# Scaling exponentials on GpSimd in both attention blocks, three banks for a chunk's projections, norms spread over a group

## The chip, the cores and the metric
The kernel runs on one core of a Trainium2 chip. The metric is the device time of one execution in microseconds (us), as the median of several runs.

## What is computed
The reference is a gated transformer step in float32 on x, 64 batches of 128 tokens with 128 channels, and a context of 77 tokens with 64 channels. Only the two attention blocks matter here; each is this, with 16 heads of 32:

```python
xn, yn = _ln(x, ...), _ln(y, ...)
q, k, v = (einsum of xn, yn, yn with wq, wk, wv)
a = softmax(q k^T * D ** -0.5)
if causal: a = a * mask
x_out = x + (a v) @ li1_w + li1_b
```

The first block (a1) is causal self-attention, 128 keys, and its input goes through one more norm with gain and shift. The second (a2) attends to the context, 77 keys. The mask is applied after the softmax, so denominators sum over all keys. An MLP follows each block, then a mixture of experts; neither is touched.

## The kernel before
Both blocks are `attention` (L207), written as one program for each engine, and each engine works strictly in the order written; semaphores tie them together. A group is 4 batches, a chunk is 4 heads of one group, so a group has 4 chunks (0 to 3) and a block 16 groups, 64 chunks. PSUM has 8 banks: four for the scores of the four heads (`ps_s`), two for turned exponentials (`ps_t`), one for projections (`ps_p`), one for the weighted sums (`ps_o`).

For a chunk, TensorE makes scores, queries on partitions (`scores`, L384). VectorE takes the negated maximum of each head (`maxima`, L672); ScalarE makes four exponentials a head with it as bias and sums them by row (`exps`, L550). TensorE turns the exponentials of a head, four transpositions (`turn`, L403); VectorE takes them to SBUF, in a1 with the mask multiplied in (`take_turned`, L677). TensorE makes the weighted sums (`values`, L430); VectorE normalises or copies them (`normalise`, L701). After the fourth chunk TensorE makes the output projection of one batch a chunk (`project_out`, L448), and VectorE adds it to the residual (`residual`, L715). `scores` of the next chunk waits for all exponentials of this one (L394), because banks are shared.

The denominators enter in two ways. In a2 (`SCALED`, L223) VectorE makes the reciprocals of each head (`reciprocal`, L697), GpSimd multiplies the exponentials by them in place (`scale`, L893), and `turn` waits for that. In a1 `turn` waits for the exponentials alone; one reciprocal covers four heads (L690), GpSimd widens it to 32 columns a head (`spread`, L884), TensorE turns that (`turn_rden`, L421) into the sums' bank, ScalarE copies it to SBUF (`take_rden`, L562), and VectorE multiplies the sums by it.

The projections of the next group are spread over the chunks of this one by a table written by hand (`pieces`, L227 to L236): chunk, place, what ("z" turned input, "y" turned context, "q", "k", "v"), part, and the engine that takes the result to SBUF. A piece starts only when the piece before it has been taken, since all are in `ps_p` (L355). Places A to D are points in each engine's chunk: TensorE's in L464 (a1) and L484 (a2), ScalarE's in L575, between exponentials, VectorE's in L724 and L760.

The input of group g + 2 is normalised while group g is worked on: VectorE's statistics in chunks 0 and 2 (L745 and L747, L780 and L782), GpSimd's passes in chunks 1 to 3 (L899). In a1 `first` (L838) is five passes: the root, two for the norm, two for gain and shift.

Of the kernel before, what the change touches and what calls it, by code (L numbers as in the profile page):

```python
# [206 lines left out]
def attention(nc, d, w, name):  # L207
# [15 lines left out]
    SCALED = not self_attn  # L223

    if self_attn:  # L227
        pieces = [(0, "A", "z", 0, "act"), (0, "B", "q", 0, "act"), (0, "C", "k", 0, "act"),
# [3 lines left out]
    else:  # L232
        pieces = [(0, "A", "z", 0, "act"), (0, "B", "y", 0, "act"), (0, "C", "q", 0, "act"), (0, "D", "k", 0, "act"),
# [3 lines left out]
    piece_at = {(chunk, place): i for i, (chunk, place, *_) in enumerate(pieces)}  # L237
    NP = len(pieces)
    taken_per_group = {e: sum(p[4] == e for p in pieces) for e in ("act", "dve")}

    def taken(group, i):

        e = pieces[i][4]
        return e, group * taken_per_group[e] + sum(p[4] == e for p in pieces[:i + 1])

    with ExitStack() as ctx:
# [32 lines left out]
        rden_wide = sb("rden_wide", [P, BG, HPC, HEAD_D]) if not SCALED else None  # L279
        eT = sb("eT", [keys, 2 * HPC, TOK])  # L280
        norm = sb("norm", [P, TOK]) if not SCALED else None
# [20 lines left out]
        recip, spread_out, rden_turned, norm_done = sem("recip"), sem("spread_out"), sem("rden_turned"), sem("norm_done")  # L302
# [11 lines left out]
        def bank_of(g, i):  # L314
            return first_banks[i % len(first_banks)] if g == 0 else ps_p
# [33 lines left out]
        def _(pe):  # L349
            def piece(g, i):  # L350
# [4 lines left out]
                if g > 0:  # L355
                    eng_, n = taken(g, i - 1) if i else taken(g - 1, NP - 1)
                    pe.wait_ge(taken_sem[eng_], n)
                elif i >= len(first_banks):
                    eng_, n = taken(g, i - len(first_banks))
                    pe.wait_ge(taken_sem[eng_], n)  # L360
# [9 lines left out]
                elif what == "q":  # L370
                    if c == 0:
                        pe.wait_ge(taken_act, taken(g, 0)[1])
                    last = nc.tensor.matmul(bank[:, :], aw.wq[:, bcols(c)], zT[:, :], start=True, stop=True)  # L373
                elif what == "k":
                    if c == 0 and not self_attn:
                        pe.wait_ge(taken_act, taken(g, 1)[1])
# [37 lines left out]
            def sums_left(n):  # L414

                if n > 0:
                    pe.wait_ge(oT_done, n)
                if n >= HC:
                    pe.wait_ge(xo_done, n - HC + 1)

            def turn_rden(n):  # L421

                pe.wait_ge(spread_out, n + 1)
                sums_left(n)
                for b in range(BG):
                    wide = rden_wide[:, b, :, :].rearrange("p h d -> p (h d)")
                    last = nc.tensor.transpose(ps_o[:, bcols(b)], wide, w.ident[:, :])
                last.then_inc(rden_turned, 1)

            def values(n):  # L430
# [5 lines left out]
                if SCALED:  # L436
                    sums_left(n)
                else:
                    pe.wait_ge(norm_done, n + 1)
# [18 lines left out]
            def place(n, where):  # L458
                g, c = divmod(n, HC)
                i = piece_at.get((c, where))  # L460
                if i is not None and exists(g + 1):
                    piece(g + 1, i)

            def chunk(n):  # L464

                place(n, "A")
                if n > 0:
                    turn(n - 1, HPC - 1)
                if n > 1:
                    values(n - 2)  # L470
                turn(n, 0)
                place(n, "B")
                if n > HC:
                    project_out(n - HC - 1)
                turn(n, 1)
                place(n, "C")
                turn(n, 2)
                place(n, "D")
                if n > 0:
                    turn_rden(n - 1)  # L480
                if n + 1 < CHUNKS:
                    scores(n + 1)
# [1344 lines left out]
```

## Time and profile before

| | us |
|---|---|
| median of 3 runs | 1992.44 |
| lowest, highest | 1985.88, 1994.24 |
| profiled execution, its own time | 1991.56 |
| its span, first to last instruction | 1989.8 |
| mean granted TensorE clock, share of full speed | 0.943 |

The first block works from about 57 to 640 us, the second from about 804 to 1370; the two MLPs, the routing and the experts fill the rest. In the profile, PE is TensorE's matmuls, PEld its weight loads, DVE VectorE, ACT ScalarE, POOL GpSimd. Float32 products of 128x512 appear as two matmuls each. Names such as `a_ps_t` stand for both blocks. An instruction's idle time is that of its engine just before it, and the releaser is what ended it.

### The profile page before, as it was taken

The page shows a single profiled execution, that of the slowest core. Times are in us where ns is not written, and L with a number is a line of the kernel's source. Part 1 is how long each engine was busy: PE and PEld are TensorE (multiplying, and loading weights), DVE is VectorE, ACT ScalarE, POOL GpSimd, SP SyncE. Part 2 cuts the span into 40 slices and gives each one's busy share as a digit, 9 for nine tenths or more (in the row PEclk, how much of TensorE's full clock was granted, in tenths as well). Part 3 has the DMA queues.
Part 4 walks back from the last instruction along what each step waited for, and adds up shares of the span by engine and source line. Part 5 has one row for each costly group of instructions (what it writes and reads, how often), then busy time and mean ns, then how long its engine had stood idle before and what let it go on. Part 6 is the DMA issues. An engine that isn't in the chain of part 4 may idle for free. (4 is left out here: it accounts for less than half of the span.)

```text
span 1989.8 us, 50304 instructions
## 1 busy us (share of the span) xinstructions
PE 1686.4 (85%) x16824; PEld 1271.5 (64%) x16824; DVE 1354.1 (68%) x3874; ACT 1243.5 (62%) x5495; POOL 925.7 (47%) x1003
## 2 busy tenths in 40 slices
PE   3699999999997896799999999996998059999970
PEld 2366666767666665366666666665776059999970
DVE  1488888888876676377877777776675525676651
ACT  0488888888886442477777777774454036666650
POOL 3434334343310466455555555533222377775526
PEclk9899999999999998699999999999999569999995
DMA  3000000004300000000000000003100023434322
GB/s 85 12 7 13 7 7 12 7 13 131 89 2 2 1 1 4 4 5 3 5 4 3 5 3 5 2 2 105 30 28 22 19 86 118 119 112 124 103 85 80
DMA packets 111277, 72.91 MB, mean 37 GB/s; under 512 B 18208, under 2 KB 104224, under 8 KB 111072
## 3 DMA queue, kind: packets, MB, share of 16 engines
q1 hardware_dynamic: 97552, 46.92, 8.3%
q0 software_dynamic: 9824, 21.78, 3.7%
q8 instruction: 116, 1.90, 0.4%
q10 hardware_dynamic: 3696, 1.58, 0.3%
q14 instruction: 89, 0.73, 0.1%
HBM read 36.68 MB, written 33.55 MB: 35 GB/s over the span
## 5 line engine op out<-in xcount | busy, mean ns | idle before, releaser
L557 ACT ACTIVATE a_e<-a_ps_s,a_nmax 128x128 f32<-128x128 f32 (+1 forms) x2048 | 680.2, 376 | 173.3 <-DVE a_nmax L675 172.9
L557 ACT ACTIVATION_READ_ACCUMULATOR a_e<-a_ps_s,a_nmax 128x1 f32 x2048 | 485.4, 237 | 0.0
L411 PEld LDWEIGHTS a_ps_t<-ident,a_e 128*128 128x128 f32 (+1 forms) x2048 | 237.8, 146 | 201.6 <-issue 81.0
L675 DVE TENSOR_REDUCE a_nmax<-a_ps_s 128x4 f32<-128x512 f32 (+1 forms) x512 | 278.5, 576 | 107.5 <-PE a_ps_s L398 107.5
L411 PE MATMUL a_ps_t<-ident,a_e 128*128 128x128 f32 (+1 forms) x2048 | 312.4, 281 | 28.5 <-POOL a_e L897 17.6
L897 POOL TENSOR_TENSOR a_e<-a_e,a_rden 128x308 f32<-128x308 f32 x256 | 179.3, 701 | 245.0 <-DVE a_rden L699 243.6
L1648 ACT ACTIVATE moe_h<-moe_ps_h,moe_w 128x128 f32<-128x128 f32 x640 | 183.1, 369 | 99.7 <-PE moe_ps_h L1602 98.6
L688 DVE COPY a_eT<-a_ps_t 77x512 f32<-77x512 f32 x256 | 169.1, 679 | 66.1 <-PE a_ps_t L411 65.8
L684 DVE TENSOR_TENSOR a_eT<-a_ps_t,later 128x512 f32<-128x512 f32 x256 | 173.7, 679 | 31.7 <-PE a_ps_t L411 27.1
L1602 PE MATMUL moe_ps_h<-moe_xT,moe_w 128*128 128x128 f32 x1280 | 171.3, 277 | 5.5 <-ACT moe_xT L1638 4.0
L1525 POOL DMA_INDIRECT moe_back<-y_slots,slot x128 | 125.6, 981 | 104.3 <-DMA y_slots<-moe_y 38.7
L398 PEld LDWEIGHTS a_ps_s<-a_k,a_q 32*128 32x128 f32 x4096 | 129.8, 188 | 63.7 <-issue 59.8
L1614 PE MATMUL moe_ps_y<-moe_w,moe_h 128*128 128x128 f32 x1280 | 170.0, 276 | 0.3 <-ACT moe_h L1648 0.3
L398 PE MATMUL a_ps_s<-a_k,a_q 32*128 32x128 f32 (+1 forms) x4096 | 149.3, 282 | 23.7 <-ACT a_e L557 19.6
L1511 POOL DMA_INDIRECT x_slots<-xo,slot x128 | 130.1, 1017 | 73.4 <-issue 38.7
L1602 PEld LDWEIGHTS moe_ps_h<-moe_xT,moe_w 128*128 128x128 f32 x1280 | 157.2, 193 | 6.7 <-ACT moe_xT L1638 4.9
L1614 PEld LDWEIGHTS moe_ps_y<-moe_w,moe_h 128*128 128x128 f32 x1280 | 156.6, 193 | 0.5 <-ACT moe_h L1648 0.5
L373 PE MATMUL a_ps_p<-a_zT,a_wq 128*128 128x512 f32 x244 | 140.7, 660 | 0.1
L454 PEld LDWEIGHTS a_ps_o<-a_li,a_oT 128*128 128x128 f32 x960 | 120.8, 191 | 30.9 <-DVE a_oT L712 19.4
L443 PE MATMUL a_ps_o<-a_eT,a_v 128*32 128x128 f32 (+1 forms) x4096 | 138.4, 276 | 1.3 <-ACT a_norm L567 0.8
L454 PE MATMUL a_ps_o<-a_li,a_oT 128*128 128x128 f32 x960 | 127.3, 275 | 2.9 <-DVE a_oT L712 2.1
L891 POOL COPY a_rden_wide<-a_rden 128x512 f32<-128x512 f32 x64 | 39.3, 614 | 193.0 <-DVE a_rden L695 193.0
(222 smaller groups left out, 2961.7 us busy)
## 6 DMA issues: line engine op xcount, KB each, us to landing
x_slots<-zeros SPq DMA_DIRECT2D x4, 2560.0 KB, 21.1
moe_x<-x_slots SPq DMA_DIRECT2D x160, 64.0 KB
y_slots<-moe_y SPq DMA_DIRECT2D x160, 64.0 KB
a_xin<-in_x SPq DMA_DIRECT2D x16, 256.0 KB, 2.8
a2m_xin<-in_x SPq DMA_DIRECT2D x16, 256.0 KB, 3.2
out<-xr POOLq DMA_DIRECT2D x8, 512.0 KB, 4.7
w<-in_W SPq DMA_DIRECT2D x1, 2048.0 KB, 8.2
w<-in_W SPq DMA_DIRECT2D x8, 256.0 KB, 4.2
```

What stands on the lines that cost most here:

```text
L373: last = nc.tensor.matmul(bank[:, :], aw.wq[:, bcols(c)], zT[:, :], start=True, stop=True)
L398: last = nc.tensor.matmul(ps_s[j][:, bcols(b, WIDE)], q[g % 2][head_rows(j), c, bcols(b)], k[g % 2][head_rows(j), at:at + WIDE], start=Tru ...
L411: last = nc.tensor.transpose(ps_t[j % 2][0:keys, bcols(b)], e[:, j, b, :], w.ident[:, :])
L454: last = nc.tensor.matmul(bank[:, bcols(b)], oT[g % 2][:, c, bcols(b)], aw.li1[:, c, :], start=(c == 0), stop=(c == HC - 1))
L557: last = nc.scalar.activation(e[:, j, b, :], ps_s[j][:, b * WIDE:b * WIDE + keys], ACT.Exp, bias=nmax[:, j, b:b + 1], accum_out=den[:, n % ...
L675: nc.vector.tensor_reduce(nmax[:, j, :], s, axis=AX.X, op=ALU.max, negate=True).then_inc(maxed, 1)
L684: nc.vector.tensor_tensor(dst.rearrange("t (b s) -> t b s", s=SEQ), ps_t[j % 2][:, :].rearrange("t (b s) -> t b s", s=SEQ), over_batches(w ...
L688: nc.vector.tensor_copy(dst, ps_t[j % 2][0:keys, :]).then_inc(turned_out, 1)
L897: nc.gpsimd.tensor_tensor(e[:, j, :, :], e[:, j, :, :], by, ALU.mult).then_inc(e_scaled, 1)
L1602: last = nc.tensor.matmul(ps_h[p][:, f * P:(f + 1) * P], w1[k][:, f * P:(f + 1) * P], xT[p][:, :], start=True, stop=True)
L1614: last = nc.tensor.matmul(ps_y[k][:, 0:C], h[p][:, f, :], w2[k][:, f * C:(f + 1) * C], start=(f == 0), stop=(f == FC - 1))
L1648: last = nc.scalar.activation(h[p][:, f, :], ps_h[p][:, f * P:(f + 1) * P], ACT.Relu, bias=w1[k][:, FF + f:FF + f + 1])
```

## The change
Both blocks now use one order. Exponentials are scaled by GpSimd before they are turned in a1 too; the widened reciprocals, their turning, their copy and the multiplication by them are gone, and the sums are only copied. The pieces have new places: "z" and "y" of a group come in chunk 3 of the group two before it (written as chunk -1), "q" of a chunk one chunk earlier than it was, and each place has a bank: B and C in `ps_p`, E in `ps_o`, D in `ps_t[0]`. ScalarE takes E, C and D after the last exponential of a chunk, only B between exponentials. The output projection moves from `ps_o` to `ps_p`, to a place ahead of `values`, one chunk later. VectorE's statistics move to chunks 1 (second norm) and 3 (first norm, of group g + 3); GpSimd's passes are split over chunks 0 to 3, with gain and shift (`affine`) on their own in chunk 1.

```diff
 
-    SCALED = not self_attn
-
...
-        pieces = [(0, "A", "z", 0, "act"), (0, "B", "q", 0, "act"), (0, "C", "k", 0, "act"),
-                  (1, "A", "q", 1, "act"), (1, "B", "v", 0, "dve"), (1, "C", "k", 1, "act"), (1, "D", "v", 1, "dve"),
-                  (2, "A", "q", 2, "act"), (2, "B", "v", 2, "dve"), (2, "C", "k", 2, "act"),
-                  (3, "A", "q", 3, "act"), (3, "B", "v", 3, "dve"), (3, "C", "k", 3, "act")]
-    else:
-        pieces = [(0, "A", "z", 0, "act"), (0, "B", "y", 0, "act"), (0, "C", "q", 0, "act"), (0, "D", "k", 0, "act"),
-                  (1, "A", "q", 1, "act"), (1, "B", "v", 0, "dve"), (1, "C", "k", 1, "act"), (1, "D", "v", 1, "dve"),
-                  (2, "A", "q", 2, "act"), (2, "B", "v", 2, "dve"), (2, "C", "k", 2, "act"),
-                  (3, "A", "q", 3, "act"), (3, "B", "v", 3, "dve"), (3, "C", "k", 3, "act")]
+
+    pieces = [(-1, "C", "z", 0, "act")]
+    if not self_attn:
+        pieces += [(-1, "D", "y", 0, "act")]
+    pieces += [(0, "B", "q", 0, "act"), (0, "E", "k", 0, "act"), (0, "C", "q", 1, "act"),
+               (1, "B", "v", 0, "dve"), (1, "E", "k", 1, "act"), (1, "C", "q", 2, "act"), (1, "D", "v", 1, "dve"),
+               (2, "B", "v", 2, "dve"), (2, "E", "k", 2, "act"), (2, "C", "q", 3, "act"),
+               (3, "B", "v", 3, "dve"), (3, "E", "k", 3, "act")]
     piece_at = {(chunk, place): i for i, (chunk, place, *_) in enumerate(pieces)}
     NP = len(pieces)
+    Z = 0
+    Y = 0 if self_attn else 1
     taken_per_group = {e: sum(p[4] == e for p in pieces) for e in ("act", "dve")}
 
     def taken(group, i):
 
         e = pieces[i][4]
         return e, group * taken_per_group[e] + sum(p[4] == e for p in pieces[:i + 1])
+
+    def piece_in(n, where):
+
+        g, c = divmod(n, HC)
+        for k, chunk in ((g + 1, c), (g + 2, c - HC)):
+            if (chunk, where) in piece_at and k < G:
+                return k, piece_at[chunk, where]
+        return None
...
-            return first_banks[i % len(first_banks)] if g == 0 else ps_p
+            if g == 0:
+                return first_banks[i % len(first_banks)]
+            return {"B": ps_p, "C": ps_p, "E": ps_o, "D": ps_t[0]}[pieces[i][1]]
 
...
-                if g > 0:
-                    eng_, n = taken(g, i - 1) if i else taken(g - 1, NP - 1)
-                    pe.wait_ge(taken_sem[eng_], n)
-                elif i >= len(first_banks):
...
-                pe.wait_ge(e_scaled if SCALED else exped, i + 1)
-
+                pe.wait_ge(e_scaled, i + 1)
                 if i > 1:
                     pe.wait_ge(turned_out, i - 1)
+                if j == 2:
+                    wait_taken(n, "D")
...
+            def wait_taken(n, where):
+
+                found = piece_in(n, where)
+                if found:
+                    eng_, count = taken(*found)
+                    pe.wait_ge(taken_sem[eng_], count)
 
             def values(n):
 
...
-                else:
-                    pe.wait_ge(norm_done, n + 1)
+                if n > 0:
+                    pe.wait_ge(oT_done, n)
+                wait_taken(n + 1, "E")
                 for b in range(BG):
                     for j in range(HPC):
                         h = c * HPC + j
...
-                bank = ps_s[b] if g == G - 1 else ps_o
-                pe.wait_ge(oT_done, min(m + HC, CHUNKS))
+                bank = ps_s[b] if g == G - 1 else ps_p
+                pe.wait_ge(oT_done, (g + 1) * HC)
+                if g < G - 1:
+                    wait_taken(m + HC + 1, "C")
...
+                found = piece_in(n, where)
+                if not found:
+                    return
+                if where == "B":
+
+                    if n > HC + 1:
+                        pe.wait_ge(xo_done, n - HC - 1)
+                    else:
+                        wait_taken(n - 1, "C")
+                elif where == "C":
+                    wait_taken(n, "B")
+                elif where == "D" and n >= 0:
+                    pe.wait_ge(turned_out, n * HPC + 1)
+                elif where == "E" and n > 1:
+                    pe.wait_ge(oT_done, n - 1)
+                piece(*found)
...
-            def chunk_scaled(n):
-
-                place(n, "A")
                 if n > 0:
                     turn(n - 1, 2)
                     turn(n - 1, 3)
+                if n > HC + 1:
+                    project_out(n - HC - 2)
                 if n > 1:
                     values(n - 2)
                 place(n, "B")
+                place(n, "E")
                 turn(n, 0)
-                if n > HC:
-                    project_out(n - HC - 1)
                 place(n, "C")
                 turn(n, 1)
                 place(n, "D")
...
             def chunk(n):
                 exps(n, 0)
-                place(n, "A")
                 exps(n, 1)
                 place(n, "B")
                 exps(n, 2)
-
-                fourth = (n % HC, "D") in piece_at
-                if fourth:
-                    place(n, "C")
                 exps(n, 3)
-                place(n, "D" if fourth else "C")
-                if n > 0 and not SCALED:
-                    take_rden(n - 1)
+                place(n, "E")
+                place(n, "C")
+                place(n, "D")
...
                 if n > 0:
                     reciprocal(n - 1, 3)
-                    for j in range(3):
-                        maxima(n, j)
+                    maxima(n, 0)
+                    maxima(n, 1)
                     take_turned(n - 1, 2)
+                    maxima(n, 2)
+                if n > HC + 1:
+                    residual(n - HC - 2)
+                if n > 0:
                     take_turned(n - 1, 3)
                 reciprocal(n, 0)
                 if n > 1:
                     normalise(n - 2)
                 if n > 0:
                     maxima(n, 3)
+                reciprocal(n, 1)
                 place(n, "B")
-                reciprocal(n, 1)
                 take_turned(n, 0)
-                if n > HC:
-                    residual(n - HC - 1)
                 reciprocal(n, 2)
-                if ahead and c == 0:
-                    first_stats(g + 2, g % 2)
-                if ahead and c == 2:
+                if c == 1 and g + 2 < G:
                     second_stats(g + 2, g % 2)
+                if c == 3 and g + 3 < G:
+                    first_stats(g + 3, (g + 3) % 2)
                 take_turned(n, 1)
-                if ahead and c == 0:
-                    first_aggr(g + 2)
-                    first_var(g + 2)
-                if ahead and c == 2:
+                if c == 1 and g + 2 < G:
                     second_aggr(g + 2)
                     second_var(g + 2)
+                if c == 3 and g + 3 < G:
+                    first_aggr(g + 3)
+                    first_var(g + 3)
                 place(n, "D")
...
+            for i in range(NP):
+                take_v(0, i, 0)
+            first_norm(1)
+            second_norm(1)
+            first_norm(2)
...
-                if SCALED and n > 0:
+                if n > 0:
                     scale(n - 1, 3)
-                if exists(g + 2):
-                    if c == 1:
+                if g + 2 < G:
+                    if c == 0:
                         first(g + 2, g % 2)
+                    elif c == 1 and self_attn:
+                        affine(g + 2)
                     elif c == 2:
+                        second(g + 2, g % 2)
+                    elif c == 3:
                         residuals(g + 2)
-                    elif c == 3:
-                        second(g + 2, g % 2)
-                if n > 0 and not SCALED:
-                    spread(n - 1)
-                if SCALED:
-                    for j in range(3):
-                        scale(n, j)
+                for j in range(3):
+                    scale(n, j)
```

## Rows read from the trace of the kernel before

**Rows 1.** Windows, first block: length, busy (count) of PE, PEld, DVE, ACT, POOL; clock; DMA.
```profile
200.00:250.00 50.00, 48.73 (x583) 35.09 (x584) 42.34 (x99) 42.85 (x203) 17.73 (x19) 1.00 0.03 7
```

**Rows 2.** ScalarE's timeline, first block: start us, us, instruction, [idle before, releaser].
```profile
306.97 0.37 ACT L557 ACTIVATE a_e<-a_ps_s,a_nmax 128x128 f32<-128x128 f32 x1 [1.21 <-DVE a_nmax L675]
...
323.59 0.37 ACT L557 ACTIVATE a_e<-a_ps_s,a_nmax 128x128 f32<-128x128 f32 x1 [0.96 <-DVE a_nmax L675]
...
324.98 0.61 ACT L534 ACTIVATE a_zT<-a_ps_p 128x512 f32<-128x512 f32 x1
...
332.40 0.37 ACT L557 ACTIVATE a_e<-a_ps_s,a_nmax 128x128 f32<-128x128 f32 x1 [0.97 <-DVE a_nmax L675]
...
342.04 0.37 ACT L557 ACTIVATE a_e<-a_ps_s,a_nmax 128x128 f32<-128x128 f32 x1 [1.21 <-DVE a_nmax L675]
```

**Rows 3.** ScalarE's timeline, one group of the second block.
```profile
1005.78 0.33 ACT L557 ACTIVATE a_e<-a_ps_s,a_nmax 128x77 f32<-128x77 f32 x1 [1.37 <-DVE a_nmax L675]
...
1006.99 0.70 ACT L543 ACTIVATE a_q<-a_ps_p,a_bq 128x512 f32<-128x512 f32 x1
...
1039.76 0.33 ACT L557 ACTIVATE a_e<-a_ps_s,a_nmax 128x77 f32<-128x77 f32 x1 [1.37 <-DVE a_nmax L675]
```

**Rows 4.** ScalarE's timeline, last group of the first and of the second block.
```profile
611.92 0.37 ACT L557 ACTIVATE a_e<-a_ps_s,a_nmax 128x128 f32<-128x128 f32 x1 [1.54 <-DVE a_nmax L675]
...
619.65 0.37 ACT L557 ACTIVATE a_e<-a_ps_s,a_nmax 128x128 f32<-128x128 f32 x1 [1.54 <-DVE a_nmax L675]
...
1344.93 0.33 ACT L557 ACTIVATE a_e<-a_ps_s,a_nmax 128x77 f32<-128x77 f32 x1 [1.77 <-DVE a_nmax L675]
...
1351.73 0.33 ACT L557 ACTIVATE a_e<-a_ps_s,a_nmax 128x77 f32<-128x77 f32 x1 [1.78 <-DVE a_nmax L675]
```

**Rows 5.** TensorE's timeline, one chunk of the first block.
```profile
313.40 1.17 PE L398 MATMUL a_ps_s<-a_k,a_q 32*128 32x128 f32 x32
...
315.99 1.08 PE L443 MATMUL a_ps_o<-a_eT,a_v 128*32 128x128 f32 x32
317.00 0.66 PE L411 MATMUL a_ps_t<-ident,a_e 128*128 128x128 f32 x4
...
318.39 1.05 PE L454 MATMUL a_ps_o<-a_li,a_oT 128*128 128x128 f32 x8
319.28 0.60 PE L411 MATMUL a_ps_t<-ident,a_e 128*128 128x128 f32 x4
```

**Rows 6.** VectorE by line and shape, 150 to 550 us, then 870 to 1290 us: count | busy, mean ns.
```profile
L684 DVE TENSOR_TENSOR a_eT<-a_ps_t,later 128x512 f32<-128x512 f32 x183 | 124.3, 679 | 15.4 <-PE a_ps_t L411 12.4
...
L688 DVE COPY a_eT<-a_ps_t 77x512 f32<-77x512 f32 x197 | 130.0, 679 | 44.2 <-PE a_ps_t L411 44.2
L675 DVE TENSOR_REDUCE a_nmax<-a_ps_s 128x4 f32<-128x308 f32 x196 | 83.7, 469 | 23.0 <-PE a_ps_s L398 23.0
...
L699 DVE RECIPROCAL a_rden<-a_den 128x4 f32<-128x4 f32 x196 | 32.8, 167 | 6.1 <-ACT a_e L557 6.1
```

**Rows 7.** VectorE's timeline, merged runs, first and second block.
```profile
306.25 1.29 DVE L675 TENSOR_REDUCE a_nmax<-a_ps_s 128x4 f32<-128x512 f32 x2 [0.83 <-PE a_ps_s L398]
...
1001.78 0.84 DVE L613 BATCH_NORM_STATS2 a_st<-xr 128x6 f32<-128x128 f32 x4
...
1003.13 0.37 DVE L622 BATCH_NORM_AGGREGATE a_mv<-a_st 128x2 f32<-128x6 f32 x4
```

**Rows 8.** GpSimd by line and shape, 150 to 550 us, then 870 to 1290 us.
```profile
L869 POOL TENSOR_TENSOR xr<-a_x,a_li3b 128x512 f32<-128x512 f32 x12 | 15.3, 1279 | 0.0
...
L833 POOL TENSOR_TENSOR a_xhat<-a_xhat,a_rstd 128x512 f32<-128x512 f32 x12 | 12.5, 1042 | 1.7
L848 POOL TENSOR_TENSOR a_rstd<-a_veps,minus_half 128x4 f32<-128x4 f32 x12 | 12.1, 1008 | 67.6 <-DVE a_veps L629 67.6
...
L897 POOL TENSOR_TENSOR a_e<-a_e,a_rden 128x308 f32<-128x308 f32 x196 | 137.3, 701 | 185.0 <-DVE a_rden L699 184.1
```

**Rows 9.** Windows again: four us of the second block.
```profile
868.00:872.00 4.00, 4.00 (x39) 2.67 (x40) 2.41 (x6) 3.78 (x22) 2.57 (x3) 0.58 0.01 4
```

More of the change, by code:

```diff
@@ L301, in attention @@
         turned, turned_out = sem("turned"), sem("turned_out")
[L302 removed]
+        recip = sem("recip")
         e_scaled = sem("e_scaled")
@@ L508, in _ @@
             pe.wait_ge(taken_dve, taken_per_group["dve"])
+            for where in "CD":
+                place(-1, where)
             for n in range(CHUNKS):
-                if SCALED:
-                    chunk_scaled(n)
-                else:
-                    chunk(n)
-            if SCALED:
-                turn(CHUNKS - 1, 2)
+                chunk(n)
+            turn(CHUNKS - 1, 2)
             turn(CHUNKS - 1, 3)
+            project_out(CHUNKS - HC - 2)
             values(CHUNKS - 2)
+            pe.wait_ge(xo_done, CHUNKS - HC - 1)
             project_out(CHUNKS - HC - 1)
-            if not SCALED:
-                turn_rden(CHUNKS - 1)
             values(CHUNKS - 1)
@@ L560, in exps @@
                 last.then_inc(exped, 1)
-            def take_rden(n):
-                act.wait_ge(rden_turned, n + 1)
-                if n:
-                    act.wait_ge(oT_done, n)
-                nc.scalar.activation(norm[:, :], ps_o[:, :], ACT.Copy).then_inc(norm_done, 1)
             def place(n, where):
-                g, c = divmod(n, HC)
-                i = piece_at.get((c, where))
-                if i is not None and exists(g + 1):
-                    take(g + 1, i, (g + 1) % 2)
+                found = piece_in(n, where)
+                if found:
+                    take(*found, found[0] % 2)
             def chunk(n):
                 exps(n, 0)
-                place(n, "A")
                 exps(n, 1)
@@ L596, in _ @@
                     take(0, i, 0)
-            for where in "ABCD":
-                place(0, where)
+            for n, where in ((-1, "C"), (-1, "D"), (0, "B"), (0, "E"), (0, "C"), (0, "D")):
+                place(n, where)
             for n in range(1, CHUNKS):
                 chunk(n)
-            if not SCALED:
-                take_rden(CHUNKS - 1)
         @block.vector
@@ L666, in place @@
             def place(n, where):
-                g, c = divmod(n, HC)
-                i = piece_at.get((c, where))
-                if i is not None and exists(g + 1):
-                    take_v(g + 1, i, (g + 1) % 2)
+                found = piece_in(n, where)
+                if found:
+                    take_v(*found, found[0] % 2)
             def maxima(n, j):
@@ L784, in chunk_scaled, with first_norm @@
                 take_turned(n, 1)
-                if ahead and c == 0:
-                    first_aggr(g + 2)
-                    first_var(g + 2)
-                if ahead and c == 2:
+                if c == 1 and g + 2 < G:
                     second_aggr(g + 2)
                     second_var(g + 2)
+                if c == 3 and g + 3 < G:
+                    first_aggr(g + 3)
+                    first_var(g + 3)
                 place(n, "D")
-            for g in range(2):
-                first_stats(g, g)
+            def first_norm(g):
+                first_stats(g, g % 2)
@@ L795, in _, with second_norm @@
                 first_aggr(g)
                 first_var(g)
-                second_stats(g, g)
+            def second_norm(g):
+                second_stats(g, g % 2)
                 second_aggr(g)
                 second_var(g)
-                if g == 0:
-                    for j in range(HPC):
-                        maxima(0, j)
-                    for i in range(NP):
-                        take_v(0, i, 0)
-            for n in range(CHUNKS):
-                if SCALED:
-                    chunk_scaled(n)
-                else:
-                    chunk(n)
@@ L810, in _ @@
-            if SCALED:
-                reciprocal(CHUNKS - 1, 3)
-                take_turned(CHUNKS - 1, 2)
+            first_norm(0)
+            second_norm(0)
+            for j in range(HPC):
+                maxima(0, j)
+            for i in range(NP):
[3 more added lines that the diff above has]
+            first_norm(2)
+            for n in range(CHUNKS):
+                chunk(n)
+            reciprocal(CHUNKS - 1, 3)
+            take_turned(CHUNKS - 1, 2)
@@ L813, in _ @@
+            residual(CHUNKS - HC - 2)
             take_turned(CHUNKS - 1, 3)
-            if not SCALED:
-                reciprocals(CHUNKS - 1)
             normalise(CHUNKS - 2)
@@ L921, in _ @@
                 first(g, g)
+                if self_attn:
+                    affine(g)
                 second(g, g)
@@ L925, in _ @@
                 chunk(n)
-            if SCALED:
-                scale(CHUNKS - 1, 3)
-            else:
-                spread(CHUNKS - 1)
+            scale(CHUNKS - 1, 3)
             pool.wait_ge(res_done, G)
```

124 lines of the change are left out of this document (19 added, 105 removed).

## Prediction
> Times are in us. A group is four batches, a chunk is four heads of a group, chunks 0 to 3 make a group, and each attention block has 16 groups. T is the moment at which TensorE starts a chunk's scores.
>
> **What bounds the kernel now.** The chain of waits that ended last lies wholly in the expert stage, which is not touched, so I read the two blocks by windows, then engine by engine. In 50 us of the first block TensorE is busy 48.7, ScalarE 42.9, VectorE 42.3, GpSimd 17.7, at full clock [rows 1]. That looks like a TensorE bound, but a busy TensorE includes pipeline tails, so I looked for the loop. On ScalarE the first exponential of each chunk is the one that waits, for VectorE's maximum, and the pattern repeats: from 306.97 to 342.04 a group takes 35.07, of which chunks 2 and 3 take 16.62, chunk 0 8.81, chunk 1 9.64 [rows 2]. In the second block a group takes 33.98 [rows 3]. Where no projections are left, in the last group, a chunk takes 7.73 and 6.80 [rows 4]. That is the bare loop: exponentials done, scores, first maximum, exponentials again. Four exponentials take 1.39 in the first block (from 323.59 to the tile taken at 324.98) and 1.21 in the second [rows 2, 3], so 5.5 and 4.8 of the loop are exponentials and 2.2 and 2.0 the hand-over. Projections taken between exponentials make up the rest. So the room is (35.07 - 4 x 7.73) = 4.2 a group in the first block and (33.98 - 4 x 6.80) = 6.8 in the second, 15 groups each: 165 us if all of it went.
>
> **The prices.** TensorE, start to start: values 1.01, the output projection 0.89, a turn with a projection behind it 1.39, scores with a projection and a turn 2.59 [rows 5]. A projection streams 2 x 512 columns, the output projection 8 x 128, the same; so a projection is 0.9, a turn 0.5, scores 1.2. VectorE: a pass of 128x512 is 0.68, a maximum in the second block 0.47, a small reciprocal 0.17 [rows 6]; behind each other passes start 0.6 apart (two in 1.29), four statistics are 0.84, four aggregates 0.37 [rows 7]; with the variance 0.55 follow the statistics. GpSimd: a normalising pass 1.04, a root 1.01, an affine or residual pass 1.28, a scaling in the second block 0.70 [rows 8]. The first block's scaling is not in the trace; it has the form of the normalising pass (in place, broadcast factor, 128x512), so I take 1.05. Its bounds are 0.70 and 1.28, the nearest other rows. Hand-overs between engines take 0.04 to 0.2.
>
> **The change part by part.** Taken away in the first block, per chunk: the turning of the widened reciprocals (0.5 of TensorE, a turn's price), ScalarE's copy of them (0.6, as the tile of that size at 324.98 [rows 2], in the hand-over, where it costs nothing), one GpSimd copy. Added: three reciprocals on VectorE (0.1 to 0.17 each) and four scalings, 4.2, on GpSimd. With norms of 11.3 a group (3.1, 2.6, 3.1, 2.5), GpSimd is then full for 28 to 29 of 35: not the bound, but each scaling now stands between exponentials and turn.
> In both blocks key and query takes move behind the last exponential, into the hand-over; two takes there (0.6 to 0.7 each) fit in 2.2, so they are free. The exception is chunk 0, whose query 0 stays between the second and third pair of takes and now is projected only after both old turns, the output projection and the values. Banks: query, value and output projection alternate in one, keys wait in the sums' bank for the normalising copy, which a projection of 0.9 covers. Norm statistics move to chunks 1 and 3 on VectorE, just ahead of the last take of turned exponentials, and their aggregates stand ahead of the next chunk's first work. No DMA is added; the input load that waits for a group's normalised rows is let go a chunk earlier, and nothing waits for it.
>
> I walk one group of the first block, each step behind its slowest input.
> Chunk 3: VectorE's last take of the chunk before ends at T+0.8, because its turn directly precedes the scores. Reciprocal 3 ends 0.9, its scaling 2.05, the turn starts 2.2, output projection 2.65, values 3.55, their copy ends 5.4, the fourth maximum 6.0, reciprocal 1 6.1, the value taken 6.65; turn 0 at 6.35, the group-ahead transposition 6.8, scaling 1 7.2, turn 1 7.3, next scores 7.8. VectorE has reciprocal 2, statistics (0.84), last take, aggregates (0.55) behind it and reaches reciprocal 3 only 2.0 after those scores.
> Chunk 0: reciprocal 2.0, scaling 3.1, turn 3.25, output projection 3.7, values 4.6, query 5.6 to 6.65. ScalarE has had nothing since about 5.3; it takes the query until 7.25, then two times four exponentials until 10.0, hand-over 0.3: 10.3, against 8.81 now [rows 2].
> Chunk 1: VectorE has caught up, TensorE is the bound: scores 1.2, four turns 2.0, output 0.9, values 1.0, four projections 3.6, 0.2 lost at waits: 8.9. The second value and the aggregates leave reciprocal 3 late by 1.3.
> Chunk 2: reciprocal 1.3, scaling 2.4, turn 2.6, output 3.05, values 4.0, copy ends 5.75, fourth maximum 6.35, value taken 7.05, query 7.45, turn 1 8.3, scores 8.8.
> Sum 7.8 + 10.3 + 8.9 + 8.8 = 35.8 against 35.07: 15 x 0.7 = +11.
> The second block walked alike, with maxima 0.47, scalings 0.70, exponentials 1.21 and a key projection of 0.6 (an estimate, 308 of 512 columns): chunk 3 7.7 (its reciprocal then late by 1.5), chunk 0 9.3, chunk 1 8.35, chunk 2 8.0, together 33.35 against 33.98: 15 x -0.6 = -9.
> Ends: GpSimd now puts one norm (3.1) ahead of the first scaling in each block, about +3 each; the first block's last group goes at about 8.0 instead of 7.73 a chunk (reciprocal 1 stands behind the fourth maximum, then 1.05 of scaling) and its last scaling follows the last exponentials, +2. Sum: 11 - 9 + 6 + 2 = **+10** on the profiled execution's 1991.56, which lies 0.9 under the median shown: 2002.
>
> With a first-block scaling of 0.70 or 1.28, chunks 3, 0 and 2 move by about 0.35 down or 0.25 up: -16 or +11.
>
> What GpSimd costs VectorE: in the second block the take of 512 columns is 0.68 beside scalings, in the first 0.68 without any [rows 6], so I charge nothing. The Trainium skill (Perfetto Trace Analysis, Optimizing Scalar/DVE Operations) says that these two engines share an SBUF read port, so that moving work between them might not help. By that rule a scaling of 1.05 would hold VectorE as long; it is the last rival.
>
> **The rivals.**
> *VectorE is not late* (faster). If its passes overlap better, or the statistics fit into the wait for turn 1, reciprocal 3 comes at 0.9 in every chunk. The first block then goes at 7.8 + 9.4 + 8.9 + 8.2 = 34.3, the second at 7.6 + 8.65 + 8.3 + 7.7 = 32.25: 15 x (-0.8 - 1.7) + 8 = -29: 1962. For it: VectorE has 7 to 8 of work in chunks of over 8, and the room above is real. Against: the statistics stand ahead of a take whose turn ends only at the next scores.
> *The clock falls* (slower). In the second block one stretch of 4 us ran at 0.58, between the two levels of 1.2 and 2.4 GHz, just after a chunk 0 in which TensorE had waited [rows 9]; that costs 4 x 0.42 = 1.7. The first block's window stands at 1.00 [rows 1]. After the change TensorE waits in chunk 0 of both blocks, for ScalarE, for over 1 us. It decides from about every second group on: 15 x 1.7 = +25, 2026; in each group +51. The Trainium skill (TensorE: Matmul & The Clock Gate, A second HAM failure mode: psum-queue depth-cycling) says that short pauses between groups of matmuls that go round PSUM banks make the clock swing. The trace agrees for the second block, where few such stretches occur, not for the first.
> *The shared port* (slower, and far). VectorE's slack of about 1.5 a chunk would be eaten by 4.2 of scalings: 64 x 2.7 = +170, 2170. The equal takes [rows 6] speak against it.
> That the change does not what it says is hardly possible: the turned reciprocals are gone from the code. That the banks bring nothing is part of the forecast: a projection's bank is free before TensorE comes to it.
>
> **How the numbers follow.** About 0.5%, 10 us, is what a measurement can tell here. Forecast 0.5, spread by 12 around 2002, so half of it within 0.5% and nearly half above (0.26 same, 0.22 slower, 0.02 faster). VectorE not late 0.27, spread by 15 (0.23 faster, 0.04 same). Clock 0.2 (slower). Port 0.03 (slower). Together 0.25 faster, 0.30 same, 0.45 slower. The range goes from 1962, the faster rival's middle, to 2032, the clock falling in somewhat more than half of the groups; it holds the scaling's bounds, 1986 and 2013. The forecast's own range is 1990 to 2014.
>
> **What would show it.** Right: chunk 0 is the longest in both blocks, with ScalarE idle about 1 ahead of the query's take; GpSimd's scaling in the first block at 1.05; VectorE's reciprocal 3 coming 1.5 to 2 after the scores at chunk 0; chunks 1 shorter than now; no late maxima in the last group. Wrong: a group of the first block under 34.5, or chunk 0 under 9.4 (then ScalarE does not wait for the query); granted clock under 0.97 over a block (then the clock rival); 128x512 takes above 0.7 (then the port).

## The result, and the profile after

The changed kernel takes 1983.38 us, the median of 12 runs (1981.77 to 1987.28), against 1992.60 of 12 runs of the kernel before: ratio 0.9958 (0.9950 to 0.9967). That is a gain of 9 us where 10 of loss were forecast: inside the range, within 0.5% of no change, on the other side of it. The profiled execution took 1982.9 with a span of 1981.2 at a mean granted clock of 0.940.

First the loop. TensorE's timeline of the kernel after, the scores of one group of the first block and of one of the second (start, duration; the brackets give the wait ahead and who ended it):

```profile
359.53 1.17 PE L399 MATMUL a_ps_s<-a_k,a_q 32*128 32x128 f32 x32
...
369.89 1.17 PE L399 MATMUL a_ps_s<-a_k,a_q 32*128 32x128 f32 x32 [1.05 <-ACT a_e L540]
...
378.70 1.17 PE L399 MATMUL a_ps_s<-a_k,a_q 32*128 32x128 f32 x32
...
387.28 1.17 PE L399 MATMUL a_ps_s<-a_k,a_q 32*128 32x128 f32 x32
...
395.10 1.17 PE L399 MATMUL a_ps_s<-a_k,a_q 32*128 32x128 f32 x32
...
1031.22 1.13 PE L399 MATMUL a_ps_s<-a_k,a_q 32*128 32x77 f32 x32
...
1040.66 1.13 PE L399 MATMUL a_ps_s<-a_k,a_q 32*128 32x77 f32 x32 [0.72 <-ACT a_e L540]
...
1064.44 1.13 PE L399 MATMUL a_ps_s<-a_k,a_q 32*128 32x77 f32 x32
```

Chunk 0 is the longest of both blocks, 10.36 and 9.44, and only the scores behind it waited: for ScalarE. ScalarE's timeline, the query's take in these two chunks:

```profile
366.26 0.69 ACT L526 ACTIVATE a_q<-a_ps_p,a_bq 128x512 f32<-128x512 f32 x1 [1.31 <-PE a_ps_p L374]
...
1037.38 0.69 ACT L526 ACTIVATE a_q<-a_ps_p,a_bq 128x512 f32<-128x512 f32 x1 [1.53 <-PE a_ps_p L374]
```

Why the query is late stands on VectorE's timeline around the first of them:

```profile
359.35 0.17 DVE L659 RECIPROCAL a_rden<-a_den 128x4 f32<-128x4 f32 x1
359.44 0.84 DVE L581 BATCH_NORM_STATS2 a_st<-a_xin 128x6 f32<-128x128 f32 x4
360.19 0.67 DVE L651 TENSOR_TENSOR a_eT<-a_ps_t,later 128x512 f32<-128x512 f32 x1
360.79 0.37 DVE L590 BATCH_NORM_AGGREGATE a_mv<-a_st 128x2 f32<-128x6 f32 x4
361.19 0.17 DVE L597 TENSOR_SCALAR a_veps<-a_mv 128x4 f32<-128x4 f32 x1
361.26 0.17 DVE L659 RECIPROCAL a_rden<-a_den 128x4 f32<-128x4 f32 x1
361.35 1.26 DVE L642 TENSOR_REDUCE a_nmax<-a_ps_s 128x4 f32<-128x512 f32 x2
```

The reciprocal at 361.26 is number 3 of the chunk before. It comes 1.73 after the scores at 359.53, behind statistics, the last take and aggregates. The last scaling follows at 361.52, turn 3 at 362.61, output projection and values behind it, the query projection at 365.10.

GpSimd by line and shape, the scalings of the first block and of the second; and windows, 50 us of the first block, which answer to [rows 1]:

```profile
L812 POOL TENSOR_TENSOR a_e<-a_e,a_rden 128x512 f32<-128x512 f32 x180 | 186.4, 1041 | 85.5 <-DVE a_rden L659 85.5
...
L812 POOL TENSOR_TENSOR a_e<-a_e,a_rden 128x308 f32<-128x308 f32 x188 | 131.7, 701 | 167.0 <-DVE a_rden L659 165.9
```

```profile
200.00:250.00 50.00, 45.87 (x558) 31.57 (x557) 42.55 (x111) 38.99 (x191) 39.18 (x38) 1.00 0.03 8
```

GpSimd went from 17.7 to 39.2 busy, VectorE from 42.3 to 42.6, takes of 512 columns stayed at 0.68 and the clock at 1.00. So in the whole groups of the first block neither the port nor the clock made the difference.

Chunks from scores to scores (us), from such timelines of each kernel, a whole group of each block; the experiments' rows are used further below:

| | first block: 0, 1, 2, 3 | group | second block: 0, 1, 2, 3 | group |
|---|---|---|---|---|
| forecast | 10.3, 8.9, 8.8, 7.8 | 35.8 | 9.3, 8.35, 8.0, 7.7 | 33.35 |
| before | 8.80, 9.61, 8.34, 8.31 | 35.07 | 9.02, 9.20, 7.80, 7.96 | 33.98 |
| after | 10.36, 8.81, 8.58, 7.82 | 35.57 | 9.44, 8.49, 7.76, 7.53 | 33.22 |
| query later | 9.24, 9.08, 8.57, 7.82 | 34.72 | 8.65, 8.70, 7.76, 7.53 | 32.64 |
| aggregates later | 9.99, 8.81, 8.71, 7.82 | 35.33 | 8.96, 8.49, 7.69, 7.53 | 32.67 |
| both | 9.62, 9.08, 8.71, 7.81 | 35.22 | 8.31, 8.70, 7.69, 7.53 | 32.23 |
| short scaling | 9.38, 8.81, 7.98, 7.75 | 33.91 | 9.43, 8.49, 7.76, 7.53 | 33.21 |
| statistics in chunk 2 | 8.31, 9.08, 8.71, 8.62 | 34.72 | 7.65, 8.70, 7.69, 7.66 | 31.71 |
| aggregates in a gap | 8.40, 9.08, 8.57, 7.95 | 34.00 | 7.65, 8.70, 7.76, 7.66 | 31.78 |

So the walk was right to 0.25 in each chunk, and yet the total has the other sign. Most of the answer lies where groups are not whole. TensorE's timeline of the kernel after, chunk 0 of the last group but one of the first block:

```profile
572.93 1.17 PE L399 MATMUL a_ps_s<-a_k,a_q 32*128 32x128 f32 x32
...
582.37 1.17 PE L399 MATMUL a_ps_s<-a_k,a_q 32*128 32x128 f32 x32 [1.05 <-ACT a_e L540]
```

Here chunk 0 takes 9.44 instead of 10.36: no later group is left whose statistics would stand ahead of it. In the second block it is 8.44 instead of 9.44. In group 1 chunk 0 takes 9.08 and 8.47: the trace shows no output projection ahead of the query there, since none is due yet, and in the first block ScalarE's take of the query waits 0.42 instead of 1.31.

The other thing is in the trace of before, in the second block: two groups whose chunk 1 takes 10.83 and 10.88 instead of 9.20. TensorE's timeline there, and windows over the stretch (the granted clock is the 0.66):

```profile
1208.06 1.13 PE L398 MATMUL a_ps_s<-a_k,a_q 32*128 32x77 f32 x32 [0.54 <-ACT a_e L557]
...
1218.93 1.13 PE L398 MATMUL a_ps_s<-a_k,a_q 32*128 32x77 f32 x32 [0.24 <-ACT a_e L557]
```

```profile
1210.00:1214.00 4.00, 4.00 (x43) 2.81 (x42) 2.02 (x6) 3.91 (x24) 2.26 (x3) 0.66 0.00 0
```

The 0.66 is a mean: windows of 1 us show 0.50, the lower of the clock's two levels (1.2 of 2.4 GHz), from 1210 to 1212, and 1.00 from 1213 on. This came after a chunk 0 in which TensorE had waited. [Rows 9] is the other one, with 0.50 from 868 to 871. The kernel after has no such group.

**The ledger**, by the two profiled executions (-8.6):

| | forecast | measured |
|---|---|---|
| first block, whole groups (2 to 13) | 12 x 0.73 = +8.8 | 12 x 0.50 = +6.0 |
| its groups 1 and 14 | 2 x 0.73 = +1.5 | -1.0 -0.8 = -1.8 |
| its group 0 and its last | 0.73 + 3 + 2 = +5.7 | +0.8 +1.6 = +2.4 |
| second block, whole groups (2 to 13) | 12 x -0.63 = -7.6 | 12 x -0.76 = -9.1 |
| its groups 1 and 14 | 2 x -0.63 = -1.3 | -1.8 -2.3 = -4.1 |
| its group 0 and its last | -0.63 + 3 = +2.4 | +0.9 +0.5 = +1.4 |
| falls of the clock in before, gone | none | -3.3 |
| outside the two blocks | none | -0.2 |

The columns add up to +9.5 (+10 in the prediction) and, rounded, -8.7. The last groups are counted to the end of their last output projection. Group 0 is the least certain: with the same code it took 56.87 in before and 54.73 in the first experiment's kernel, 57.70 in after and 59.27 in the second's; in the second block 56.19 and 59.09 with the code of before, 57.10 and 56.78 with that of after. Groups 1 and 14 agree within 0.1 where the clock did not fall.

### The profile page after: what moved, and what is told of

It reads as the page before. It is cut to its first block and busy times, and to the rows that moved or that the text cites. A ratio compares the mean times of both kernels' runs of the same rounds, so it can differ in the third digit from the quotient of the medians.

```text
span 1981.2 us, 49932 instructions
## 1 busy us (share of the span) xinstructions
PE 1655.2 (84%) x16568; PEld 1237.1 (62%) x16568; DVE 1363.4 (69%) x4066; ACT 1213.3 (61%) x5431; POOL 1149.7 (58%) x1195
## 5 line engine op out<-in xcount | busy, mean ns | idle before, releaser
L812 POOL TENSOR_TENSOR a_e<-a_e,a_rden 128x512 f32<-128x512 f32 (+1 forms) x512 | 444.5, 871 | 369.6 <-DVE a_rden L659 368.2
L540 ACT ACTIVATION_READ_ACCUMULATOR a_e<-a_ps_s,a_nmax 128x1 f32 x2048 | 470.3, 230 | 0.0
L413 PE MATMUL a_ps_t<-ident,a_e 128*128 128x128 f32 (+1 forms) x2048 | 322.5, 283 | 64.9 <-POOL a_e L812 62.0
L413 PEld LDWEIGHTS a_ps_t<-ident,a_e 128*128 128x128 f32 (+1 forms) x2048 | 232.7, 145 | 214.5 <-POOL a_e L812 135.2
L642 DVE TENSOR_REDUCE a_nmax<-a_ps_s 128x4 f32<-128x512 f32 (+1 forms) x512 | 283.3, 575 | 67.0 <-PE a_ps_s L399 66.9
L655 DVE COPY a_eT<-a_ps_t 77x512 f32<-77x512 f32 x256 | 174.3, 681 | 65.8 <-PE a_ps_t L413 65.2
L374 PE MATMUL a_ps_p<-a_zT,a_wq 128*128 128x512 f32 x242 | 131.6, 627 | 0.8 <-ACT a_zT L517 0.8
L448 PE MATMUL a_ps_p<-a_li,a_oT 128*128 128x128 f32 x960 | 127.0, 275 | 0.0
L1590 DVE COPY moe_w<-w 128x516 f32 x160 | 70.5, 441 | 80.4 <-issue 63.2
L526 ACT ACTIVATE a_q<-a_ps_p,a_bq 128x512 f32<-128x512 f32 x121 | 87.0, 719 | 52.1 <-PE a_ps_p L374 50.9
```

What stands on the lines that cost most here:

```text
L540: last = nc.scalar.activation(e[:, j, b, :], ps_s[j][:, b * WIDE:b * WIDE + keys], ACT.Exp, bias=nmax[:, j, b:b + 1], accum_out=den[:, n % ...
L642: nc.vector.tensor_reduce(nmax[:, j, :], s, axis=AX.X, op=ALU.max, negate=True).then_inc(maxed, 1)
L655: nc.vector.tensor_copy(dst, ps_t[j % 2][0:keys, :]).then_inc(turned_out, 1)
L812: nc.gpsimd.tensor_tensor(e[:, j, :, :], e[:, j, :, :], by, ALU.mult).then_inc(e_scaled, 1)
```

## The experiments

Each kernel is the kernel after with one edit; ratios are to the kernel before.

**1 and 2. One block at a time.** The function of before for one block, that of after for the other.

```diff
-    attention(nc, d, w, "a1")
+    attention_old(nc, d, w, "a1")    # the first; the second does so with "a2"
```

> First block by the code of before, second block by that of after. Theory (the first block lost, the second won): from the two traces the stretch from the first scores of the first block to those of the second is 7.7 us longer after (747.5 to 755.3), so this kernel should take about 1983.4 - 7.7 = 1976, ratio 0.992. Rival (both blocks gained a little): it lies above after, 1985 to 1990. Rival (the blocks are even, and the gain is the missing clock falls): about 1983 to 1985.

> First block by the code of after, second block by that of before. Theory: the second block alone won 15.1 us from its first to its last scores (554.9 to 539.9), so this kernel should take about 1983.4 + 15 = 1998, slower than before (ratio 1.003); of that 15, 3.3 are two clock falls that may or may not come again, so 1995 to 2000, and its trace should show falls of about 1.6 us in chunks 1 of the second block. Rival (both blocks gained): about 1988, below before.

Measured: first block as before, 1975.13, ratio 0.9921 (0.9908 to 0.9935); second block as before, 2001.96, ratio 1.0055 (1.0042 to 1.0069). Against the 1983.38 of the kernel after, the change costs 8 us in the first block and gains 19 in the second. The first result is 1 us from what was expected, the second 2 us above its range. The fall of the clock came back with the old second block, in another group (TensorE's timeline of the second kernel, a chunk 1 of 10.88):

```profile
1320.33 1.13 PE L1038 MATMUL a_ps_s<-a_k,a_q 32*128 32x77 f32 x32 [0.53 <-ACT a_e L1197]
...
1331.21 1.13 PE L1038 MATMUL a_ps_s<-a_k,a_q 32*128 32x77 f32 x32 [0.24 <-ACT a_e L1197]
```

**3. The query of chunk 0 taken one pair of exponentials later.**

```diff
                 exps(n, 1)
-                place(n, "B")
                 exps(n, 2)
+                place(n, "B")
                 exps(n, 3)
```

> After, but ScalarE takes the query of chunk 0 after the third head's exponentials instead of after the second's. Theory (ScalarE stands idle 1.3 us a group ahead of that query, which TensorE makes only behind values): chunk 0 falls from 10.36 to about 9.5 in the first block and from 9.44 to about 8.6 in the second; 15 groups each, about -25 us, 1958. Rival (chunk 0 is held by the late reciprocal on VectorE, and TensorE's third projection waits for the query's take anyway): chunk 0 unchanged within 0.2, 1980 to 1984.

Measured 1966.56, ratio 0.9877 (0.9862 to 0.9892): 17 us below the kernel after, where 25 were expected. ScalarE's timeline, the take in question:

```profile
327.63 0.69 ACT L526 ACTIVATE a_q<-a_ps_p,a_bq 128x512 f32<-128x512 f32 x1
```

It has no wait ahead of it any more, and chunk 0 gave back 1.12 and 0.79. Chunk 1 took 0.27 and 0.21 of that, which I had not reckoned with; why was not followed. The wait that the prediction named is real.

**4. Aggregates and variance behind reciprocal 3 of the next chunk.** This takes the 0.55 from ahead of that reciprocal.

```diff
                     reciprocal(n - 1, 3)
+                    if c == 2 and g + 2 < G:
+                        second_aggr(g + 2)
+                        second_var(g + 2)
+                    if c == 0 and g + 2 < G:
+                        first_aggr(g + 2)
+                        first_var(g + 2)
...
                 take_turned(n, 1)
-                if c == 1 and g + 2 < G:
-                    second_aggr(g + 2)
-                    second_var(g + 2)
-                if c == 3 and g + 3 < G:
-                    first_aggr(g + 3)
-                    first_var(g + 3)
```

> After, but VectorE's aggregates and variance (0.55 us) stand behind the reciprocal of the fourth head in the next chunk instead of ahead of it. Theory (the late reciprocal starts the chain scaling, turn, output projection, values, query of chunk 0): chunk 0 falls by about 0.5 us in both blocks (10.36 to 9.85, 9.44 to 8.95), chunk 2 by 0.2 to 0.4 in the first block; about -20 us in all, 1963. Rival (the query's place between exponentials alone holds chunk 0): no change there, 1980 to 1985, or slower because GpSimd's norm gets its variance later.

Measured 1976.28, ratio 0.9926 (0.9912 to 0.9939): 7 us below the kernel after, where 20 were expected. VectorE's timeline, and GpSimd's beside it:

```profile
324.60 0.17 DVE L659 RECIPROCAL a_rden<-a_den 128x4 f32<-128x4 f32 x1
324.69 0.35 DVE L590 BATCH_NORM_AGGREGATE a_mv<-a_st 128x2 f32<-128x6 f32 x4
325.07 0.84 DVE L597 TENSOR_SCALAR a_veps<-a_mv 128x4 f32<-128x4 f32 x1
325.83 1.27 DVE L642 TENSOR_REDUCE a_nmax<-a_ps_s 128x4 f32<-128x512 f32 x2
```

```profile
324.85 1.04 POOL L812 TENSOR_TENSOR a_e<-a_e,a_rden 128x512 f32<-128x512 f32 x1 [0.39 <-DVE a_rden L659]
...
326.06 1.02 POOL L769 TENSOR_TENSOR a_rstd<-a_veps,minus_half 128x4 f32<-128x4 f32 x1 [0.17 <-DVE a_veps L597]
```

The variance, four elements a partition, went from 0.17 to 0.84. It is issued while the scaling runs (324.85 to 325.89) and ends with it (325.91): VectorE stood still for GpSimd. The maxima wait behind it, and with them the first exponential: in chunk 0 of the first block it comes 3.19 after the scores, 2.52 in the kernel after.

**5. Both edits together.**

> The edits of the two runs before it together: query of chunk 0 taken after the third head, aggregates behind the fourth reciprocal. Theory (one chain, scaling to turn to output projection to values to query, entered late by VectorE and left late by ScalarE): the two add up nearly, chunk 0 from 9.24 to about 8.9 in the first block and from 8.65 to about 8.25 in the second, chunk 2 of the first block up by 0.1; about 1958. Rival (with the query out of the way TensorE's own work holds chunk 0): no change against the query's run, 1966.

Measured 1970.95, ratio 0.9889 (0.9873 to 0.9904): 4 us worse than the third alone, where 1958 was expected. In the first block chunk 0 takes 9.62 against 9.24. ScalarE's timeline, the first exponential of this chunk in the third kernel (scores at 320.89) and in this one (scores at 325.32):

```profile
323.41 0.37 ACT L540 ACTIVATE a_e<-a_ps_s,a_nmax 128x128 f32<-128x128 f32 x1 [1.65 <-DVE a_nmax L642]
```

```profile
328.51 0.37 ACT L540 ACTIVATE a_e<-a_ps_s,a_nmax 128x128 f32<-128x128 f32 x1 [2.32 <-DVE a_nmax L642]
```

It waits 0.67 longer, for the maxima behind the long variance. In the fourth kernel the query's take still waited behind the same late start, 0.26; here it does not wait at all, and the late start lengthens the chunk. In the second block the two edits do add up in part: chunk 0 falls from 8.65 to 8.31. The profiled execution, 1975.29, is 4 us above the other three of this kernel, and its last groups are long: 25.96 and 25.27 to their last scores, at a mean clock of 0.87 and 0.80, against 23.56 and 20.92 at 1.00 after.

**6. Scaling 8 of 128 columns in the first block**, so that most denominators are left out there. It prices the scalings.

```diff
-                by = rden[n % 2][:, j, :].unsqueeze(2).to_broadcast([P, BG, keys])
+                width = 8 if self_attn else keys
+                by = rden[n % 2][:, j, :].unsqueeze(2).to_broadcast([P, BG, width])
```

> After, but in the first block GpSimd scales only 8 of the 128 exponentials of each row and batch, so most of the denominators are left out there; every wait stays. Theory (one scaling of 1.05 lies on the chain of chunk 0 and of chunk 2, none on that of chunk 1): first block's chunk 0 falls by about 0.9, chunk 2 by 0.3, chunk 1 and 3 by less than 0.2, a group from 35.57 to about 34.4, about -17 us. Rival (the scalings fill GpSimd and hold every chunk): each chunk falls by 0.7 or more, -40 us and beyond. Rival (the scaling is hidden): under 3 us.

Measured 1955.1, ratio 0.9813 (0.9797 to 0.9828): 28 us below the kernel after, where 17 were expected. A scaling took 0.24, which is 0.80 less. Chunk 0 fell by 0.98 and chunk 2 by 0.60, twice what I had put there; chunk 1 did not move. So the first-block scaling lies on the path of chunks 0 and 2 and not on that of chunk 1, as the prediction had it.

**7. The first three scalings of each block ahead of the norm of group 2**, on top of the fifth.

```diff
                     scale(n - 1, 3)
+                else:
+                    for j in range(3):
+                        scale(0, j)
...
-                for j in range(3):
-                    scale(n, j)
+                if n > 0:
+                    for j in range(3):
+                        scale(n, j)
```

> The run with both edits, and GpSimd's first three scalings of each block stand ahead of the norm of group 2 instead of behind it. Theory (the norm of 3.1 us ahead of the first scaling is the 2 to 2.5 by which each block's first chunk grew): the first chunk of each block falls by 2 to 3, -4 to -5 us against the run with both edits. Rival (that chunk waits for something else, or the later norm holds the next chunk): no change within 1.

Measured 1971.92, ratio 0.9894 (0.9879 to 0.9909), the same as the fifth. TensorE's timeline, the first three scores of the second block:

```profile
808.89 2.01 PE L399 MATMUL a_ps_s<-a_k,a_q 32*128 32x77 f32 x32 [0.61 <-ACT a_k L530]
...
841.25 1.13 PE L399 MATMUL a_ps_s<-a_k,a_q 32*128 32x77 f32 x32
...
852.69 1.13 PE L399 MATMUL a_ps_s<-a_k,a_q 32*128 32x77 f32 x32
```

The first chunk is down to 32.4 from 35.3, and the second up by more than that, to 11.4: GpSimd's norm is only moved behind. So this order does not save what the prediction charged here with +3 a block. In the kernel after, the first chunk is longer by 1.8 and 2.5 than in before, and the rest of group 0 gives part of that back (+0.8 and +0.9 over the group).

**8. The first norm's statistics in chunk 2, its aggregates in chunk 3**, on top of the seventh.

```diff
-                    if c == 0 and g + 2 < G:
-                        first_aggr(g + 2)
-                        first_var(g + 2)
+                    if c == 3 and g + 3 < G:
+                        first_aggr(g + 3)
+                        first_var(g + 3)
...
-                if c == 3 and g + 3 < G:
+                if c == 2 and g + 3 < G:
                     first_stats(g + 3, (g + 3) % 2)
```

> The run before it in this list, and VectorE's statistics of the first norm stand in chunk 2 instead of chunk 3, their aggregates in chunk 3. Theory (statistics ahead of the last take make the next chunk's start late wherever they stand): chunk 0 falls by about 0.5, chunk 3 grows by about 0.6, the sum is the same within 5 us. Rival (only chunk 0 is hurt by a late start, because only it has a query between its exponentials): chunk 0 falls, chunk 3 stays, -15 us.

Measured 1955.78, ratio 0.9812 (0.9799 to 0.9825): 16 less than the seventh, where the sum was expected to stay within 5. Chunk 0 fell by 1.3 and 0.66, chunk 3 rose by 0.81 and 0.13. The traces show two reasons. In the first block the first exponential comes 1.30 earlier in chunk 0 (1.89 after the scores, 3.19 before) and only 0.87 later in chunk 3 (2.79, 1.92 before): the move makes less lateness. In the second block it comes 0.74 earlier and 0.58 later, and chunk 3 hides most of it: 0.13 of 0.58, where the first block's hides little, 0.81 of 0.87. The expectation's rival, that only chunk 0 is hurt because of its query, holds for the second block alone.

**9. The query later, statistics in chunk 2, aggregates in chunk 3 ahead of the take of turn 0**, where VectorE waits anyway and at most the end of a scaling is under way.

```diff
+                exps(n, 2)
                 place(n, "B")
-                exps(n, 2)
...
                 place(n, "B")
+                if c == 3 and g + 3 < G:
+                    first_aggr(g + 3)
+                    first_var(g + 3)
                 take_turned(n, 0)
...
-                if c == 3 and g + 3 < G:
+                if c == 2 and g + 3 < G:
                     first_stats(g + 3, (g + 3) % 2)
...
-                if c == 3 and g + 3 < G:
-                    first_aggr(g + 3)
-                    first_var(g + 3)
                 place(n, "D")
```

> After, with the query of chunk 0 behind the third head, the statistics of the first norm in chunk 2, their aggregates in chunk 3 where VectorE waits for turn 0; second norm and first scalings as in after. Theory (a late first reciprocal and a late first maximum are what chunk 3 paid in the run before): first block's chunk 0 stays at 8.3, chunk 3 falls from 8.6 to about 8.1, a group from 34.72 to about 34.1; second block as before within 0.2 a group; about 1949. Rival (chunk 3 is held by the statistics' own 0.84, wherever the aggregates stand): chunk 3 stays at 8.6, 1954 to 1958.

Measured 1952.15, ratio 0.9802 (0.9789 to 0.9815), 3 above what was expected and the shortest of the kernels that scale everything. ScalarE's timeline, first block, chunk 0, again with no wait ahead of the query:

```profile
321.41 0.75 ACT L526 ACTIVATE a_q<-a_ps_p,a_bq 128x512 f32<-128x512 f32 x1
```

The variance takes 0.25 there. Chunk 3 takes 7.95 (8.62 in the eighth), and whole groups are now 1.1 and 2.2 below the kernel before. Not all of it arrives: the second block's last group takes 26.85 to its last scores at a mean clock of 0.75, where the kernel after has 20.92 at 1.00 (profiled executions).

**10. The fourth edit with the short scaling**: does the variance wait for the scaling or for its place in the order? Most denominators of the first block are left out again.

> The run with the aggregates behind the reciprocal, and in the first block GpSimd scales only 8 of 128 exponentials (0.24 instead of 1.04; most denominators left out there). In the run without this the variance on VectorE took 0.84 in the first and 0.50 in the second block, against 0.17 in after, and ended when GpSimd's scaling ended. Theory (a two-port VectorE operation waits while GpSimd's scaling runs): the variance falls to 0.17 to 0.25 in the first block and stays 0.50 in the second. Rival (the variance waits for its own aggregates, which end just ahead of it): 0.84 stays in both.

Measured in one run, 1947.31. VectorE by line, the variances of the first and of the second block (count | busy, mean ns), in the fourth kernel and in this one:

```profile
L597 DVE TENSOR_SCALAR a_veps<-a_mv 128x4 f32<-128x4 f32 x11 | 9.3, 844 | 0.4
...
L600 DVE TENSOR_SCALAR a_veps<-a_mv 128x4 f32<-128x4 f32 x11 | 5.5, 502 | 0.4
```

```profile
L597 DVE TENSOR_SCALAR a_veps<-a_mv 128x4 f32<-128x4 f32 x11 | 1.9, 170 | 0.4
...
L600 DVE TENSOR_SCALAR a_veps<-a_mv 128x4 f32<-128x4 f32 x11 | 5.5, 504 | 0.4
```

In the same place in the order, 844 ns beside a scaling of 1041, 502 beside one of 701, and 170 where a scaling of 239 ends as the variance is issued. It waits for the scaling's end.

## Why the prediction was right and wrong

**Where it held.** Chunk 0 as the longest of both blocks, ScalarE waiting over 1 us ahead of the query (1.31, 1.53), reciprocal 3 late by 1.7 behind statistics and aggregates, a scaling of 1.04 where 1.05 was taken: experiments 3, 4, 6 and 8 each take a part of that chain away and chunk 0 shrinks. The loss in the first block and the gain in the second are shown by experiments 1 and 2. Of the rivals, VectorE was late, the clock did not fall in whole groups, and the port did not lengthen the takes. Some of the nearness is luck: in the second block chunks 0 and 1 were walked 0.14 short each, chunks 2 and 3 0.24 and 0.17 long.

**Where it failed: the sum.** Two of its steps were wrong: "15 x", which let groups 1 and 14 go by the walk of a whole group, and "Ends", which put +3 on each block's start and +2 on the first block's last group. Groups 1 and 14 were thereby put at +0.2 over both blocks and measure -5.9. The prediction did not walk them, and chunk 0 lacks there part of the work that makes it late: the output projection in group 1, the statistics in group 14. In the first block they alone fall under the 34.5 that it had named as a sign of being wrong (34.09 and 34.29). Group 0 and the last group were put at +8.1 and measure +3.8. The last one's +1.6 is near the +2; the start was put too high, though by how much is known only to about 2 a block. Together these steps are off by 10, which takes the forecast to about no change.

Two smaller terms make it a gain. Whole groups cost +0.50 and -0.76 instead of +0.73 and -0.63, twelve times each: 4 us, above all chunk 2, walked at 8.8 and 8.0 and measured at 8.58 and 7.76. And 3.3 us between the two profiled executions are the clock: [rows 9] was read as a risk of the change, but such falls came in groups 1 to 14 of the old second block, in both of its profiled executions, and in none of the ten with the new one. Why they come in one or two groups and not in others that pause alike stays open.

## What to carry to other kernels

A steady group times the number of groups is not a loop's time: walk the second and the last-but-one group too, for what a chunk lacks there, and look through all groups of the kernel before for odd ones that a change may remove. Work spread over a group belongs where it delays the next chunk's first step least: the same statistics and aggregates cost 16 us more in front of chunk 0 than in front of chunk 3. A tensor_scalar from SBUF to SBUF is put where no GpSimd pass is due.

## What the runs showed of the hardware

The variance, VectorE's tensor_scalar from SBUF to SBUF with four elements a partition, stands still for the whole of a GpSimd tensor_tensor that runs beside it (experiments 4 and 10: 0.17, 0.50, 0.84). Takes from PSUM (0.68 with and without scalings), four statistics (0.84 as before) and reciprocals (0.17), which run beside such passes too, did not. The Trainium skill (SBUF — State Buffer, Who interferes with whom) has it that a VectorE operation of a two-port kind and a GpSimd one exclude each other for a whole instruction. The traces agree for this one: VectorE waited, and the scaling kept its 1.04. So the port that was the prediction's last rival is there, at a price of 0.3 to 0.7 for one small operation, not at 4.2 a chunk.
